# First attention: staging and first transposes of a group inside the previous maxima, two homes for staged queries, shared key copies in group 1

## The diff under test

The opening of a group (staging of keys, transposes of key chunk 0, staging of queries, transposes of query chunk 0 and key chunk 1) was in the list after the previous block's last maxima. Now, for groups 1 to 3, its five steps are spread among the last 14 maxima of that previous block. The last "q2" of the previous block, which stood within the opening, now comes behind the fifth step of the new block's maxima. Staged queries of group 3 also lie in xnT, so that staging of group g waits for the last "q2" of group g - 2 only. And key chunks 2 and 3 of group 1 are copied by ScalarE and VectorE, two heads each, where ScalarE copied all four.

```diff
--- before.py
+++ after.py
@@ -63,14 +63,11 @@
 
 def preparation0():
 
+
     out, late = [], None
-    for g, c in BLOCKS0:
-        if c == 0:
-            out += [(("stagek", g), 3), (("k", g, 0), 1)]
-            if late:
-                out.append((late, 1))
-            out += [(("stageq", g), 3), (("q", g, 0), 1), (("k", g, 1), 1)]
-            late = None
+    opening = lambda g: [(("stagek", g), 3), (("k", g, 0), 1), (("stageq", g), 3), (("q", g, 0), 1), (("k", g, 1), 1)]
+    out += opening(0)
+    for at, (g, c) in enumerate(BLOCKS0):
         if c + 1 < NC:
             out.append((("q", g, c + 1), 1))
         if c + 2 < NC and g:
@@ -83,6 +80,10 @@
             for b in range(c + 1):
                 n = min(GH, TPC // (i + 1)) if b == c else 1
                 items += [(("max", g, c, i, b, h, n), 1) for h in range(0, GH, n)]
+        following = BLOCKS0[at + 1] if at + 1 < len(BLOCKS0) else None
+        if following and following[1] == 0:
+            for k, step in zip((6, 8, 11, 15, 18), reversed(opening(following[0]))):
+                items.insert(len(items) - k, step)
         if late:
             items.insert(5, (late, 1))
         if (g, c) == (0, 0):
@@ -184,7 +185,8 @@
     return seq
 
 
-K_BY_DVE = {(g, c): 2 * g + c % 2 + 1 for g in range(NG) for c in ((0, 1) if g else (2, 3))}
+K_SHARED = ((0, 2), (0, 3), (1, 0), (1, 1), (1, 2), (1, 3), (2, 0), (2, 1), (3, 0), (3, 1))
+K_BY_DVE = {step: i + 1 for i, step in enumerate(K_SHARED)}
 
 
 class Ring:
@@ -508,7 +510,7 @@
 
         def queries(g):
 
-            return xnT[:].rearrange("p (n h r) -> p n h r", n=NT, h=GH) if g == 1 else stageq[:]
+            return xnT[:].rearrange("p (n h r) -> p n h r", n=NT, h=GH) if g % 2 else stageq[:]
 
         def diag(c, jt):
             return max(0, P * (jt - TPC * c))
@@ -1346,8 +1348,8 @@
                     wait_turn(dve, ring0, ("k", step[1] - 1, NC - 1))
                     stage_keys(step[1], slice(0, NT))
                 elif kind == "stageq" and step[1]:
-                    if step[1] > 1:
-                        wait_turn(dve, ring0, ("q2", (0, 2)[step[1] - 2], NC - 1))
+                    if step[1] >= 2:
+                        wait_turn(dve, ring0, ("q2", step[1] - 2, NC - 1))
                     stage_queries(step[1], slice(0, NT))
                 elif kind == "k" and step[1:] in K_BY_DVE:
                     _, g, c = step
```

## The program it belongs to

```python
qkv = _layernorm(x) @ w_qkv.T                  # 2048 x 384
q, k, v = (qkv[0], qkv[1], qkv[2])             # 16 heads, 8 wide
q = _rms_norm(q, q_norm_w)
k = _rms_norm(k, k_norm_w)
q, k = _rope(q, k, cos, sin)
attn = jnp.einsum('bhqd,bhkd->bhqk', q, k) * scale
attn = jnp.where(causal, -jnp.inf, attn)
attn = jax.nn.softmax(attn, axis=-1)
out = jnp.einsum('bhqk,bhkd->bhqd', attn, v)
x = x + out @ w_proj.T
```

## The kernel as it stood

| | before |
|---|---|
| median of 3 runs | 1641.32 us (1639.38 to 1641.61) |
| profiled execution | 1638.4 us, span 1636.2 us |
| TensorE busy (PE) | 1535.1 us, 94% of the span |
| VectorE busy (DVE) | 1266.7 us, 77% |
| ScalarE busy (ACT) | 947.4 us, 58% |
| GpSimd busy (POOL) | 837.6 us, 51% |
| mean granted TensorE clock | 0.987 of full speed |

### Profiler output for the unedited kernel

The page is one execution under the profiler, slowest core; times in us unless marked ns, Lnnn a source line. Parts: engine busy times, 40 slices in busy tenths (PEclk is TensorE's granted clock), DMA queues, the critical chain, the costliest instruction groups (busy, mean ns, idle before and its releaser), DMA issues.

```text
span 1636.2 us, 27776 instructions
## 1 busy us (share of the span) xinstructions
PE 1535.1 (94%) x8408; PEld 991.1 (61%) x8408; DVE 1266.7 (77%) x2577; ACT 947.4 (58%) x1596; POOL 837.6 (51%) x942
## 2 busy tenths in 40 slices
PE   6889999999999997779999999999999999999998
PEld 5556655565565566557667566566566666665565
DVE  7978877787688437678788888888888887878765
ACT  5465557656755744345655655755656656556653
POOL 3820000000001124559668788789689699697553
PEclk9999999999999999979999999999999999999999
DMA  2000000000000000000000000000000000000000
GB/s 65 1 1 1 1 1 1 1 1 1 1 1 1 1 13 13 0 13 1 1 13 1 1 13 1 10 4 1 13 1 1 13 1 1 1 1 1 1 7 20
DMA packets 13672, 9.39 MB, mean 6 GB/s; under 512 B 3744, under 2 KB 13536, under 8 KB 13536
## 3 DMA queue, kind: packets, MB, share of 16 engines
q1 hardware_dynamic: 13536, 7.63, 1.7%
HBM read 6.58 MB, written 1.05 MB: 5 GB/s over the span
## 4 chain that ended last, share of the span: by engine, by line
PE 61%; POOL 18%; DVE 11%; issue 5%; ACT 4%; DMA 0%; DVEq 0%; SPq 0%; ACTq 0%; POOLq 0%
PE ps L748 9%; PE ps L964 9%; PE ps L782 8%; PE ps L767 7%; PE ps L931 5%; PE ps L952 4%; POOL gs L1743 4%; PE ps L953 4%; PE ps L704 3%; POOL gsum L1744 3%; POOL z L606 3%; POOL onm L600 3%; POOL h_qk L1745 2%; DVE den L1594 2%; DVE gt L1546 2%
## 5 line engine op out<-in xcount | busy, mean ns | idle before, releaser
L1231 ACT ACTIVATE pbuf<-ps 128x512 f32<-128x512 f32 x512 | 301.6, 599 | 166.6 <-PE ps L953 162.8
L1076 ACT ACTIVATE pbuf<-ps 128x1024 f32<-128x1024 f32 (+3 forms) x320 | 280.4, 897 | 186.2 <-PE ps L770 96.4
L1374 DVE TENSOR_REDUCE mxp<-ps 128x1 f32<-128x512 f32 (+2 forms) x432 | 279.3, 686 | 71.9 <-PE ps L748 57.0
L1594 DVE TENSOR_TENSOR den<-den,pbuf 128x1024 f32<-128x1024 f32 x224 | 311.5, 1391 | 1.9
L964 PE MATMUL ps<-pbuf,h_v 128*64 128x512 f32 x1024 | 249.0, 607 | 0.0
L1546 DVE TENSOR_TENSOR gt<-ps,gate 128x320 f32<-128x320 f32 x384 | 181.6, 484 | 78.9 <-POOL h_v L1753 47.8
L748 PE MATMUL ps<-kM,qT 128*128 128x512 f32 (+3 forms) x640 | 229.5, 410 | 13.7 <-ACT kM L1057 6.2
L1217 ACT ACTIVATE relu<-ps 128x512 f32<-128x512 f32 x256 | 152.1, 598 | 147.5 <-PE ps L931 112.0
L1567 DVE CUSTOM_DVE_ANT_0 relu<-ps,relu 128x512 f32<-128x512 f32 x256 | 174.4, 684 | 65.9 <-PE ps L931 56.8
L952 PE MATMUL ps<-q1T,k1T 128*128 128x512 f32 x512 | 214.8, 420 | 10.7 <-ACT pbuf L1231 9.1
L953 PE MATMUL ps<-q2T,k2T 65*128 65x512 f32 x512 | 204.0, 398 | 0.0
(11 more groups left out here) (253 smaller groups left out, 2703.6 us busy)
## 6 DMA issues: line engine op xcount, KB each, us to landing
wraw<-in_Wkv SPq DMA_DIRECT2D x16, 160.0 KB, 2.4
wraw<-in_Wq SPq DMA_DIRECT2D x8, 160.0 KB, 2.2
x<-in_x SPq DMA_DIRECT2D x4, 256.0 KB, 3.9
out<-x SPq DMA_DIRECT2D x4, 256.0 KB, 2.3
wqkv<-in_wqkvT SPq DMA_DIRECT2D x1, 192.0 KB, 3.8
masks<-in_masks SPq DMA_DIRECT2D x1, 128.0 KB, 4.5
dft<-in_dft SPq DMA_DIRECT2D x1, 128.0 KB, 2.2
wout<-in_Wo SPq DMA_DIRECT2D x2, 64.0 KB, 2.4
```

The costliest lines, as they stand in the source:

```text
L1076: nc.scalar.activation(pbuf0[:, u % NP0, :, off:CH], ps[:, b:b + 2, off:CH], ACT.Exp, scale=float(D0) ** -0.5).then_inc(s_exp, 1)
L1231: nc.scalar.activation(pbuf1[:, u % NP1, i, :], ps[:, i, :], ACT.Exp, scale=float(D1) ** -0.5).then_inc(s_exp1, 1)
L1374: v.tensor_reduce(mxp[:, i, h:h + n, b], sc.rearrange("p (h k) -> p h k", h=n), AX.X, ALU.max).then_inc(s_read0d, 1)
L1594: v.tensor_tensor(dn, dn, w, ALU.add).then_inc(s_den1, 1)
```

## Expected

TensorE was taken to bound the kernel where the change acts; gains of 2.3, 2.5 and 2.4 us less a 1.2 us charge gave a net of 6 us. Predicted: 1635.3 us, 8 times in 10 between 1629 and 1641.5.

## Timing with the edit

Change in run time: -0.23%.

The changed kernel takes 1635.63 us (median of 11 runs, 1633.81 to 1638.76), the kernel before, in as many runs, 1640.38 us (1638.07 to 1641.61). The ratio is 0.9977, with a 95% interval of 0.9968 to 0.9986: faster by 0.23%. The profiled execution took 1633.8 us, with a span of 1632.0 us, 4.2 us less than the span before.

What follows compares the result with a forecast made beforehand.

Steps and rivals of the forecast that it cites:

- TensorE bounds the first attention: Where the change acts: TensorE busy all 40.00 us at 180 to 220 us; only 60 to 100 us is VectorE-limited.
- a net of 6 us: Around the openings of groups 1 to 3: gains of 2.3, 2.5 and 2.4 us less 1.2 us, all on TensorE's path.
- this term: Group 1's late key copies, 120 to 128 us: sharing them takes perhaps 2.4 of the 3.4 us lost.
- Most of group 1's 2.8 us of idle time goes, for a charge of 1.2 us: 100 to 108 us: 2.3 us won; 1.2 us charged for VectorE-bound stretch and key copy awaiting zeroing until 92.6 us.
- scores to make while VectorE stages: At the moved openings: with maxima between the steps, TensorE has score work during staging; most of group 1's 2.8 us goes.
- the limit of that place: 60 to 100 us, under group 0's maxima: VectorE is the limit, busy 37.52 of 40 us.
- About half of what groups 2 and 3 lose: Openings of groups 2 (260 to 300 us) and 3, each losing 2.5 us: 2.5 us won; ScalarE still copies late key chunks.
- No later layer changes, so it should last to the end: Behind the first attention: later layers are unchanged, so the net gain of 6 us should last to the end.
- The way to the other side: Before 100 us: second transposes' fixed places, overfull VectorE and ScalarE held at key copy starve the foreground; 1647 us, slower 0.11.

## Looking back

### Why the prediction came out near, and which of its steps were wrong

The forecast was 1635.3 us, within 1629 to 1641.5, and faster; measured were 1635.63 us against 1640.38 us, a ratio of 0.9977 (0.9968 to 0.9986). The number and the direction hold, and so does the reading that TensorE bounds the first attention (40.00 of 40 us busy at 180 to 220 us before and after). The sum behind it doesn't: it put a net of 6 us on TensorE's path inside the first attention and nothing behind it, while in the first pair of traces the first attention ends 0.2 us earlier and the remaining 4.0 of the 4.2 us come behind it.

**The main cause of the measured gain is the smallest edit, the key copies of group 1 shared by ScalarE and VectorE.** With these (and the two homes for queries, which alter no order, and the 3.2 us were won long before group 3 is staged) and no opening moved, the kernel ran at a ratio of 0.9971 (0.9960 to 0.9981), the whole gain or more. With everything of the change but the shared copies it ran at 1.0001 (0.9991 to 1.0010). ScalarE's four copies of key chunk 3 of group 1 took 2.37 us in a row at 119.6 us; TensorE, which needs the keys for its next scores, stood still for 2.0 us, and the clock granted just behind was 0.65 in a window of 4 us. With two of the copies on VectorE TensorE was busy for 3.60 of the 4 us, the clock stayed at 1.00, and the first attention ended 3.2 us earlier. The forecast had 2.4 us for this term. With all openings moved the copies are worth less: 1.6 us, between two executions in which the copy escaped the hold that is told below (585.0 us with them and the zeroing in pieces, 586.6 us without them). Another part of what the kernels with shared copies gain lies behind the first attention and is told below.

**"Most of group 1's 2.8 us of idle time goes, for a charge of 1.2 us": wrong.** At 100 to 108 us the idle time did fall, from 2.8 to 1.5 us, but 3.8 us of a new one came ahead of it. With the shared copies kept, moving group 1's opening made the first attention end 4.5 us later (at 590.8 against 586.3 us by its last eviction of an output chunk), and the time went from a ratio of 0.9971 to 0.9995. The failed step was to look for GpSimd's zeroing only where a semaphore names it, at the first key copy, which must wait until the buffer is zero. The zeroing took hold earlier, and without a semaphore: VectorE's first staging copy from SBUF to SBUF, started 0.09 us after the zeroing, took 3.71 us in place of 0.42 and ended 0.29 us after it. The list had only two maxima between the staging of the keys and their transposes, so TensorE stood before the transposes for 3.77 us, and didn't have "scores to make while VectorE stages". It lost 3.8 us at 88 to 96 us and got a clock of 0.57 and 0.58 in the two windows from 92 us on. Three runs bear on it. With the zeroing cut into 8 pieces and no other edit the copy took 0.60 us, though the pieces went on for 2.1 us behind it; TensorE's idle time at 88 to 96 us fell to 0.9 us, the clock stayed at 1.00, and net of what the executions had lost before ScalarE's first eviction of an output chunk (at about 84 us) the first attention ended 4.3 us earlier. In a repetition of the changed kernel the copy took 3.65 us. And in an execution where VectorE came to it at 92.82 us, after the zeroing had ended, it took 0.70 us. So the hold is a matter of when the two meet: it came in three of the four executions that had the early opening and a whole zeroing. The forecast called VectorE the limit of that place, with 37.52 of 40 us busy before. TensorE had 38.22 us in the same windows, at a clock of 0.93, so neither had room for 3.3 us more of VectorE.

The Trainium skill, "SBUF — State Buffer", section "Who interferes with whom", states that a VectorE copy in a two-port mode and a GpSimd instruction take the shared port pair for a whole instruction, and the one that comes second is blocked entirely. The traces agree: the copy ended 0.29 us after the zeroing, and shorter zeroings held it shorter. In which mode the copy ran no run shows.

**"About half of what groups 2 and 3 lose": too high.** Moving their openings gave 1.4 us at the end of the first attention, on top of the shared copies and on top of group 1's move alike; 2.5 us were forecast. The forecast counted half of the idle time in those windows as the opening's, but of the 2.5 us at 260 to 300 us only 0.71 us had been waits for staging (0.48 and 0.23 us), and of group 3's another 0.70 us. These went. The 2.4 us that TensorE still lacks at 260 to 300 us are three waits for ScalarE's key copies (0.80, 0.35 and 1.27 us), the first of them new.

**"No later layer changes, so it should last to the end": wrong.** The instructions behind 600 us are the same, but not their time. Two parts can be told apart. One is small and exact: from the output eviction at 1476 us to the next one it took 29.06 to 29.09 us in all three traces of kernels without the shared copies, 28.43 to 28.47 us in all six with them. It hangs on which of two instructions starts first. Without the shared copies GpSimd started 0.01 to 0.02 us ahead of two additions of VectorE, and these took 3.58 to 3.60 us; with them VectorE was ahead by as little and needed 2.87 or 2.88 us, while GpSimd's instruction took 1.77 or 1.78 us in place of 0.72. TensorE waited 0.70 to 0.72 us for VectorE in the first case and not in the second. By these times it is a hold without a semaphore again. Why VectorE comes a few hundredths of a us sooner with the shared copies is open. The other is larger and scatters: from the last eviction of the first attention to the first one of the second the three traces without took 147.8, 146.6 and 146.9 us, the six with them 144.4 (three times), 144.9, 146.4 and 148.0 us. In the pair that was compared first, the kernel before had a granted clock of 0.60 and 0.57 in windows at 696 and 724 us, and the changed kernel 1.00 in both. Added up over that stretch, the clock that was not granted came to 13.6 us in the kernel before and 10.2 us in the changed one, and this difference of 3.4 us is the whole of theirs in time (3.35 us). But it doesn't follow the shared copies: the other two traces without them have 11.9 and 12.0 us, and so have two of the six with them. So this part isn't shown to be the change's doing, and may be chance. All in all the program behind the last eviction took 1046.1 us in the mean of the three traces without and 1043.4 us in that of the six with them.

**The way to the other side** was named as a starving foreground at 1647 us, by a VectorE that is overfull and a ScalarE held at the key copy. TensorE did stand still, but for keys that a held VectorE had not staged, and these 4.5 us were made up elsewhere.

So the near hit is luck, two errors that met. Where the opening of group 1 moved, 1.1 us were forecast as won and 4.5 us were lost; behind 600 us nothing was forecast, and 4.0 us were won in the first pair of traces, 2.7 us in the means. The starting point helped too: the forecast set out from 1641.32 us, a median of 3 runs, where 11 runs gave 1640.38 us, so it was a gain of 6.0 us against a measured one of 4.75 us.

### What to carry to other kernels

Before moving VectorE copies from SBUF to SBUF earlier, see what GpSimd runs at the new place: the hold is in no semaphore and shows only as a copy that takes several times what its twins take and ends with GpSimd's instruction. Cut a long GpSimd instruction in pieces, or put it elsewhere. Before a step is moved up, count the work that stands between it and the step that needs it: two maxima were too little cover for one staging. When a change has several parts, run each part alone: here the small part was worth the whole, and the elaborate part nothing. Only where the hold was absent did the moved openings win something inside the first attention: 1.3 us on top of the shared copies (585.0 against 586.3 us, net) and 2.9 us without them (586.6 against 589.5 us). And compare traces at milestones, not only at the end: two spans 4.2 us apart were equal to 0.2 us where the change acts.

### What the runs showed of the hardware that was not expected

- A VectorE cast of 128x512 float32, SBUF to SBUF, took 3.71, 3.65 and 3.64 us beside one GpSimd MEMSET of 128x4096 (3.5 us), 0.60 us beside MEMSETs of 128x512 (8 in 4.34 us), 0.70 us partly beside a COPY of 0.61 us, and 0.42 us alone. The maxima that VectorE reduces from PSUM ran on beside GpSimd at 0.69 us each.
- One kernel's executions differed by up to 2.3 us already at 84 us (83.92 and 86.23 us for the first eviction), and from there to the end of the first attention agreed to 0.1 us.
- A pause of TensorE costs more than its length. With 3.8 us idle at 88 to 96 us came two windows at 0.57 and 0.58 of the full clock, from 92 to 100 us, so TensorE worked for most of them at the lower of its two levels (1.2 of 2.4 GHz); with the pause avoided by the pieces the first attention ended 4.3 us earlier, more than the 3.1 us by which the copy was shorter. The Trainium skill, "TensorE: Matmul & The Clock Gate", section "Part 1: The HAM clock gate", states that activity of the array is what lifts the lower clock. The rows agree: TensorE was busy for all 4.00 us of the second low window, and the next had 1.00.
- A stretch of unchanged code (1476 to 1506 us) took 0.6 us less, to within 0.04 us in each of nine traces, by whether, some 1,350 us earlier, four key copies were VectorE's or ScalarE's. In it VectorE's two TENSOR_TENSOR of 128x1024 and GpSimd's one of 128x320 start within 0.02 us of each other, and the one that is second pays: 3.59 us in place of 2.88 for VectorE, 1.78 us in place of 0.72 for GpSimd. What shifts their order is open.
